# A new first stage for a fused cross-attention and feed-forward kernel

## What was changed

Only the first stages are rewritten; from step 1 on the attention and feed-forward work of a step is the same. The large loads are split and reordered: one sequence of x, the key weights, the context, the query weights; the rest of x, the value and dense weights and the bias rows come later. TensorE first runs 13 matmuls on a tile of ones. The first maxima of sequence 0 no longer come from the stacked bf16 scores. Queries are multiplied by a mask of one head at a time (half of the heads on VectorE, half on GpSimd), and 16 fp32 matmuls of these against the fp32 keys give the scores; the maxima go to the stack in two halves. The splitting and stacking of sequence 0 is done in pieces on four engines and two DMA queues, and the rows of ones are filled by a DMA. The keys and queries of sequence 1 are made between the first ten and the last six of these scores. The values of sequence 0, the statistics of x from sequence 2 on, the gating of the biases, and the magnitudes and rounding of the feed-forward weights move into steps 0 to 2. The maxima of sequence 1 start in unit 7 of step 0 rather than unit 2. The core of the diff, engine by engine (loads, GpSimd, ScalarE, VectorE, TensorE):

```diff
+FIRST = [0, 2, 4, 6, 1, 3, 5, 7, 8, 10, 12, 14, 9, 11, 13, 15]
...
-            sp.dma_start(w_sb[:, 1], wT[:, 1]).then_inc(s_wqk, 16)
+            sp.dma_start(x_sb[:, 0], x[0]).then_inc(s_x[0], 16)
+            sp.dma_start(w_sb[:, 1], wT[:, 1]).then_inc(s_wk, 16)
             load_ctx(0)
-            sp.dma_start(x_sb[:, :, :], x.rearrange("b q d -> q b d")).then_inc(s_x, 16)
-            sp.dma_start(col_sb[:, :, :], cols).then_inc(s_col, 16)
-            sp.dma_start(w_sb[:, 0], wT[:, 0]).then_inc(s_wqk, 16)
+            sp.dma_start(w_sb[:, 0], wT[:, 0]).then_inc(s_wq, 16)
+            sp.dma_start(x_sb[:, 1], x[1]).then_inc(s_x[1], 16)
             load_ctx(1)
-            sp.dma_start(w_sb[:, 2:4], wT[:, 2:4]).then_inc(s_wvd, 16)
-            sp.dma_start(row_sb[:, :], rows.partition_broadcast(P)).then_inc(s_row, 16)
+            sp.dma_start(w_sb[:, 2], wT[:, 2]).then_inc(s_wv, 16)
+            def first_stack():
+                def k_rows(part):
+                    for t in rows_of(part, 0):
+                        sp.dma_start(stk_k[t:TR:NT, 0].rearrange("d h k -> d (h k)"), parts[:, part, 0:CH * LK]
+                                     ).then_inc(stacked[0], 16)
+                sp.wait_ge(k0_part, 2)
+                k_rows(0)
+                sp.wait_ge(k0_part1, 2)
+                k_rows(1)
+                sp.wait_ge(k0_part2, 2)
+                k_rows(2)
+                sp.wait_ge(p2_done, 1)
+                for t in rows_of(2, 1):
+                    sp.dma_start(stk_q[t:TR:NT, 0].rearrange("d h k -> d (h k)"), parts[:, 2, CH * LK:CH * KQ]
+                                 ).then_inc(stacked[0], 16)
+                sp.dma_start(row_sb[:, 0:R1], rows[0:R1].partition_broadcast(P)).then_inc(s_row, 16)
+                sp.dma_start(x_sb[:, 2:NB], x[2:NB].rearrange("b q d -> q b d")).then_inc(s_x[2], 16)
...
+            def first_masks(st):
+                gp.wait_ge(free[st.bank("Q")], st.before("Q") + 1)
+                gp.wait_ge(mask_made, 1)
+                q = kqf[:, 0, CH * LK:CH * KQ].rearrange("p (c q) -> p c q", c=CH)
+                for c in range(CH):
+                    nc.gpsimd.tensor_tensor(
+                        qm[:, HALF // 2:, c], q[:, None, c, 0:LQ].to_broadcast([P, HALF // 2, LQ]),
+                        head_mask[:, HALF // 2:, None].to_broadcast([P, HALF // 2, LQ]), ALU.mult
+                        ).then_inc(q_masked[1], 1)
+                    gp.wait_ge(q_masked[1], c + 1)
+            def first_q_split():
+                q = slice(CH * LK, CH * KQ)
+                nc.gpsimd.tensor_copy(parts[:, 0, q], kqf[:, 0, q]).then_inc(p0_done, 1)
+                gp.wait_ge(p0_done, 1)
+                nc.gpsimd.tensor_tensor(res[:, q], kqf[:, 0, q], parts[:, 0, q], ALU.subtract).then_inc(r1_done, 1)
+                gp.wait_ge(r1_done, 1)
+                nc.gpsimd.tensor_copy(parts[:, 1, q], res[:, q]).then_inc(p1_done, 1)
+                gp.wait_ge(p1_done, 1)
+                nc.gpsimd.tensor_tensor(parts[:, 2, q], res[:, q], parts[:, 1, q], ALU.subtract).then_inc(p2_done, 1)
...
+            def first_part0(st):
+                at_ = slice(LK, 2 * LK)
+                act.wait_ge(free[st.bank("K1")], st.before("K1") + 1)
+                nc.scalar.activation(parts[:, 0, at_], kqf[:, 0, at_], ACT.Copy).then_inc(k0_part, 1)
+            def first_part1(half):
+                act.wait_ge(k0_res, half + 1)
+                at_ = slice(half * LK, (half + 1) * LK)
+                nc.scalar.activation(parts[:, 1, at_], res[:, at_], ACT.Copy).then_inc(k0_part1, 1)
+            def first_q_rows(part):
+                act.wait_ge((p0_done, p1_done)[part], 1)
+                for t in rows_of(part, 1):
+                    act.dma_start(stk_q[t:TR:NT, 0].rearrange("d h k -> d (h k)"), parts[:, part, CH * LK:CH * KQ]
+                                  ).then_inc(stacked[0], 16)
+            def first_maxima(st, half):
+                name = "mTb" if half else "mTa"
+                ps = given(act, st, name).bitcast(BF16)
+                nc.scalar.activation(nmhT[:, half, :], ps[0:MR * HALF, 0:LQ], ACT.Copy
+                                     ).then_inc(free[st.bank(name)], 1)
+                act.wait_ge(free[st.bank(name)], st.before(name) + 1)
+                act.dma_start(stk_q[TR:TR + MR, 0, half * HALF:(half + 1) * HALF, 0:LQ], nmhT[:, half, :]
+                              ).then_inc(max_loaded[0] if half else first_max, 16)
...
+            def first_step(st):
+                k_evict(0, st, 0)
+                xT_evict(0, st)
+                first_part1(0)
+                k_evict(0, st, 1)
+                q_evict(0, st)
+                first_part0(st)
+                first_part1(1)
+                first_q_rows(0)
+                first_q_rows(1)
+            def second_step(st):
+                first_maxima(st, 0)
+                k_evict(1, st, 0)
+                k_evict(1, st, 1)
+                xT_evict(1, st)
+                q_evict(1, st)
+                part0(1, st)
...
+                    if b == 0 and u == 0:
+                        first_maxima(st, 1)
+                    if b == 0 and u == 1:
+                        part1(1)
+                        act.wait_ge(s_row, 16)
+                        nc.scalar.activation(tg[:, :], gates, ACT.Tanh).then_inc(tanh_done, 1)
+                    if b == 0 and u == WABS0_AT:
+                        magnitudes(0, w1_sb[:, :, :].rearrange("p c f -> p (c f)"), CH * F)
+                    if b == 1 and u == WABS1_AT:
+                        magnitudes(1, w2_sb[:, :, :].rearrange("p c f -> p (c f)"), FCH * D)
...
+            def first_maxes(lo, hi):
+                for at_ in range(lo, hi):
+                    s = FIRST[at_]
+                    dv.wait_ge(s_full, at_ + 1)
+                    V.reduce_max(mx[:, s:s + 1], ps_s[0:LQ, at_ % 3, 0:LK], AX_X).then_inc(s_read, 1)
+            def first_minus_max(half):
+                dv.wait_ge(s_read, HALF * (half + 1))
+                at_ = slice(half * HALF, (half + 1) * HALF)
+                link(V.tensor_scalar(nmh[:, half, 0, :], mx[:, at_], -1.0, None, ALU.mult))
+                V.scalar_tensor_tensor(out=nmh[:, half, 1, :], in0=mx[:, at_], scalar=-1.0, in1=nmh[:, half, 0, :],
+                                       op0=ALU.mult, op1=ALU.subtract).then_inc(nm0_ready, 1)
...
+            def first_masks(st):
+                dv.wait_ge(free[st.bank("Q")], st.before("Q") + 1)
+                q = kqf[:, 0, CH * LK:CH * KQ].rearrange("p (c q) -> p c q", c=CH)
+                for c in range(CH):
+                    V.tensor_tensor(qm[:, 0:HALF // 2, c], q[:, None, c, 0:LQ].to_broadcast([P, HALF // 2, LQ]),
+                                    head_mask[:, 0:HALF // 2, None].to_broadcast([P, HALF // 2, LQ]), ALU.mult
+                                    ).then_inc(q_masked[0], 1)
+            def first_part0(st):
+                dv.wait_ge(free[st.bank("K0")], st.before("K0") + 1)
+                V.tensor_copy(parts[:, 0, 0:LK], kqf[:, 0, 0:LK]).then_inc(k0_part, 1)
+            def first_residue(half):
+                dv.wait_ge(k0_part, half + 1)
+                at_ = slice(half * LK, (half + 1) * LK)
+                V.tensor_tensor(res[:, at_], kqf[:, 0, at_], parts[:, 0, at_], ALU.subtract).then_inc(k0_res, 1)
+            def first_part2(half):
+                dv.wait_ge(k0_part1, half + 1)
+                at_ = slice(half * LK, (half + 1) * LK)
+                V.tensor_tensor(parts[:, 2, at_], res[:, at_], parts[:, 1, at_], ALU.subtract).then_inc(k0_part2, 1)
+            def first_step(st):
+                stats(0, 1)
+                norm(0)
+                dv.wait_ge(ident_made, 1)
+                V.reduce_sum(head_mask[:, :], ident[:, :].rearrange("p (d h) -> p h d", h=HALF), AX_X
+                             ).then_inc(mask_made, 1)
+                dv.wait_ge(mask_made, 1)
+                first_part0(st)
+                first_residue(0)
+                stats(1, 2)
+                norm(1)
+                first_part2(0)
+                first_masks(st)
+                first_residue(1)
+                first_maxes(0, 1)
+                first_part2(1)
+                first_maxes(1, HALF)
+                first_minus_max(0)
+                first_maxes(HALF, NH)
+                first_minus_max(1)
+            def weight_scale(k, st):
+                ps = given(dv, st, f"ws{k}")
+                o = slice(k, k + 1)
+                V.tensor_scalar(wmean[:, o], ps[:, 0:1], 1.0 / (F * D), 1e-5, ALU.mult, ALU.max
+                                ).then_inc(free[st.bank(f"ws{k}")], 1)
+                dv.wait_ge(free[st.bank(f"ws{k}")], st.before(f"ws{k}") + 1)
+                if k == 0:
+                    link(V.tensor_copy(wdeq[:, o], wmean[:, o]))
+                else:
+                    link(V.tensor_tensor(wdeq[:, o], wmean[:, o], tg[:, 1:2], ALU.mult))
```

(148 more changed lines are left out.)

173 lines of the change are left out of this document (99 added, 74 removed).

## The program it belongs to

```python
x = x + tanh(g_xattn) * attention(layernorm(x), ctx)   # q, k, v, dense with biases, softmax over 361 keys
x = x + tanh(g_ffn) * ffn(layernorm(x))
# ffn: two "bit-linear" layers, 256 -> 1024 -> 256, with an exact gelu between them:
#   rmsnorm, rows rounded to 8 bits;  weights: w / mean|w| rounded and clipped to -1, 0, 1
```

## The kernel as it stood

| | before |
|---|---|
| time, median of 3 runs | 250.23 us (249.13 to 252.05) |
| the profiled execution, its own time | 249.76 us |
| its span in the trace | 247.9 us |
| TensorE matmul busy | 184.4 us (74%) |
| VectorE busy | 157.0 us (63%) |
| ScalarE busy | 135.3 us (55%) |
| GpSimd busy | 76.6 us (31%) |
| mean granted TensorE clock | 0.882 |
| transfers that the start needs | key or query weights 256 KB each, context of a sequence 361 KB, all of x 800 KB (100 KB a sequence) |

### One profiled run, no edit

How to read it: one execution, slowest core, us unless ns; L and a number is a source line. 1 busy time by engine, 2 the same in 40 slices (tenths; PEclk the granted TensorE clock), 3 DMA queues, 4 the chain that set the end, 5 groups by cost and what they waited for, 6 DMA issues and landing times.

```text
span 247.9 us, 4756 instructions
## 1 busy us (share of the span) xinstructions
PE 184.4 (74%) x1778; PEld 111.5 (45%) x1786; DVE 157.0 (63%) x457; ACT 135.3 (55%) x227; POOL 76.6 (31%) x66
## 2 busy tenths in 40 slices
PE   0095695899889959887988889798878988552403
PEld 0043531654556536455646556564553554330202
DVE  0080359447878786779687877877698866364340
ACT  0033453238146495958686785959585488732411
POOL 8803357526514301621170144016213002113010
PEclk9999555579999999999999999999997999975555
DMA  5932699404420630352053216103500000000000
GB/s 155 273 141 57 186 335 249 120 0 113 134 60 20 193 95 0 84 164 80 0 139 108 80 35 171 49 12 109 136 17 3 0 1 22 3 17 0 0 17 17
DMA packets 17969, 21.04 MB, mean 85 GB/s; under 512 B 2266, under 2 KB 16154, under 8 KB 17690
## 3 DMA queue, kind: packets, MB, share of 16 engines
q1 hardware_dynamic: 17946, 20.74, 29.9%
HBM read 7.84 MB, written 0.82 MB: 35 GB/s over the span
## 4 chain that ended last, share of the span: by engine, by line
PE 48%; ACT 15%; issue 15%; DVE 14%; DMA 5%; POOL 1%; POOLq 0%; SPq 0%; ACTq 0%; DVEq 0%
PE ps_o L884 10%; PE ps_m L835 7%; PE ps_m L815 7%; PE ps_t L865 6%; PE ps_s L847 5%; DVE mx L614 5%; DMA x_sb<-x 4%; PE ps_m L825 3%; PE ps_m L926 3%; ACT L506 3%; ACT pr L490 3%; ACT hg L506 2%; ACT parts L478 2%; PE ps_m L934 1%; PE ps_m L941 1%
## 5 line engine op out<-in xcount | busy, mean ns | idle before, releaser
L614 DVE TENSOR_REDUCE mx<-ps_s 100x1 f32<-100x361 f32 x128 | 60.6, 526 | 20.5 <-PE ps_s L847 20.4
L490 ACT ACTIVATE pr<-ps_t 128x400 f32<-128x400 f32 (+1 forms) x96 | 46.6, 501 | 28.8 <-PE ps_t L865 28.2
L884 PE MATMUL ps_o<-pr,va 128*32 128x100 f32 (+1 forms) x768 | 37.1, 266 | 10.6 <-ACT pr L490 10.6
L847 PE MATMUL ps_s<-stk_k,stk_q 96*128 96x361 bf16 x128 | 35.2, 350 | 1.3 <-DVE mx L614 1.1
L815 PE MATMUL ps_m<-ctx_sb,w_sb 128*128 128x361 f32 x64 | 26.4, 546 | 12.7 <-DMA w_sb<-wT 12.7
L865 PE MATMUL ps_t<-stk_q,stk_k 98*128 98x100 bf16 x384 | 32.8, 213 | 0.5 <-DMA stk_q<-nmT 0.5
L884 PEld LDWEIGHTS ps_o<-pr,va 128*32 128x32 f32 (+1 forms) x768 | 15.6, 109 | 30.1 <-issue 20.6
L407 POOL TENSOR_TENSOR xb<-x,b2g 100x256 f32<-100x256 f32 x8 | 5.9, 737 | 74.5 <-DVE mvf L666 74.5
L865 PEld LDWEIGHTS ps_t<-stk_q,stk_k 98*128 98x128 bf16 x384 | 22.0, 100 | 13.8 <-issue 5.9
L835 PE MATMUL ps_m<-w_sb,ctx_sb 128*128 128x256 f32 (+1 forms) x96 | 27.1, 423 | 1.0 <-ACT kqf L462 0.7
L386 POOL TENSOR_TENSOR res<-kqf,parts 128x978 f32<-128x978 f32 x8 | 16.5, 2058 | 28.1 <-ACT parts L478 28.1
(11 more groups left out here) (94 smaller groups left out, 278.5 us busy)
## 6 DMA issues: line engine op xcount, KB each, us to landing
stk_k<-parts SPq DMA_DIRECT2D x48, 180.5 KB, 2.9
stk_q<-parts SPq DMA_DIRECT2D x48, 64.0 KB, 2.4
ctx_sb<-ctxT SPq DMA_DIRECT2D x8, 361.0 KB, 3.1
w_sb<-w1T SPq DMA_DIRECT2D x1, 1024.0 KB, 5.2
w_sb<-w2T SPq DMA_DIRECT2D x1, 1024.0 KB, 7.8
row_sb<-rows SPq DMA_DIRECT2D x1, 897.0 KB, 12.3
x_sb<-x SPq DMA_DIRECT2D x1, 800.0 KB
out<-yo SPq DMA_DIRECT2D x8, 100.0 KB
```

The costliest lines, as they stand in the source:

```text
L490: nc.scalar.activation(pr[0:KEYS[c], u % 3, :], ps_t[0:KEYS[c], u % 2, 0:G * LQ], ACT.Exp, scale=SCALE).then_inc(exp_done, 1)
L614: V.reduce_max(mx[:, s:s + 1], ps_s[0:LQ, s % 3, 0:LK], AX_X).then_inc(s_read, 1)
L847: MM(ps_s[:, s % 3, 0:LK], stk_q[0:TR, b % RING, s, :], stk_k[0:TR, b % RING, s, :], start=True, stop=True).then_inc(s_full, 1)
L884: last = MM(ps_o[32 * j:32 * j + 32, g * LQ:(g + 1) * LQ], va[0:KEYS[c], b % 2, c, g * G + j, :], pr[0:KEYS[c], u % 3, j * LQ:(j + 1) * LQ ...
```

## Measured

New time over old: 1.0099, so slower.

| | before | changed |
|---|---|---|
| time, median of 20 runs each | 249.69 us | 252.42 us |
| ratio to before, 95% interval | 1 | 1.0099 (1.0068 to 1.013) |
| span of the profiled execution | 247.9 us | 250.6 us |
| TensorE matmul busy | 184.4 us | 197.8 us |
| VectorE busy | 157.0 us | 167.8 us |

What follows compares the result with a forecast made beforehand. The prediction took the fill, which attention of sequence 0 must wait for, as what the change shortens: 250.2 before, minus 17 for earlier attention, plus 3 given back, makes 236 us, 8 times in 10 between 229 and 243.

Steps and rivals of the forecast that it cites:

- The loads: Fill: 717 KB for the keys, 100 KB of x first, about 5 us; first key product near 7 instead of 12.65 us.
- The first maxima: Fill, sequence 0: first score product at about 13.5 us, then sixteen fp32 scores taking 10.5 us on TensorE.
- The start of attention: End of the fill: 13.5 + 10.5 + 4.5, first attention product at about 28.5 to 29 us, 17 us earlier.
- given back: ... I take 3 us: Steps 0 and 1: moved values of sequence 0, remaining statistics, weight sums and roundings cost 3 us.
- The rival that was named: Fill at half clock: scores and keys 30 instead of 15 us, attention near 44, about 254 us; slower given 0.03.

## Afterwards

### Why the prediction was wrong

**The main cause of the outcome: of 14.8 us that the new fill saves, step 0 gives back 10.7 and step 1 2.4.** The prediction was 236 us, between 229 and 243, against 250.2 before; 252.42 were measured. Attention begins at 31.09 us instead of 45.88, but step 0 takes 29.9 us instead of 19.2 and step 1 24.4 instead of 22.0; after that 1.7 us of the gain are left. Most of the loss in step 0 is an order of waits: TensorE idles 5.8 us there instead of 0.8, while the mean granted clock is 0.83 against 0.82 before. What shows it is that moving only the statistics of six sequences and two loads out of the way of step 0 shortened that step by 4.0 us and brought the kernel to 245.15 us, 2.5% under the kernel before, and that starting the maxima earlier as well shortened it by 6.4 us. (The profiled span with the statistics moved is 7.9 us shorter than that of the changed kernel; 3.2 us of it are there at the end of step 6, the other 4.7 came in step 7 and the tail, where the clock did not fall early.) The length of step 0 repeats: 29.9 us in two executions with the code of the changed kernel there, 19.2 and 19.0 with that of the kernel before, 23.5 and 23.3 with the statistics moved and the maxima earlier. And between two kernels that both keep their clock in step 7, by four spare matmuls put there, these two edits took the ratio to the kernel before from 0.9916 to 0.9704, about 5.3 us.

**The loads: right.** The prediction had the first keys near 7 us, since x no longer stands ahead of them. They start at 6.52.

**The first maxima: right in size, 1.3 us late in place.** Sixteen fp32 scores at 0.655 us were to take 10.5 us from 13.5 on. They began at 14.76 and took 8.00 us for ten and 3.65 for six, 11.65 together; the first ran at half clock (0.59 from 14.76 to 18.9 us), after TensorE had idled 3.7 us for the masks. VectorE made these masks only after the statistics and normalisation of sequence 1 (9.69 to 13.78 us), although the queries lay ready at 11.7.

**The start of attention: nearly right.** 28.5 to 29 us were predicted, 31.09 measured; 17 us of saving predicted, 14.8 measured.

**The step that failed: "given back: ... I take 3 us".** The prediction put the values of sequence 0, the remaining statistics, the weight sums and the roundings, which all move into steps 0 and 1, at 3 us together. That was a guess at their busy time, and it should have been an order of waits. The maxima of sequence 1, which the change starts in unit 7 of step 0 instead of unit 2, have no term in the sum. Measured, steps 0 and 1 give back 13.1 us. A step has twelve units on TensorE. In step 0 the terms are, by the traces:

- 2.2 us in units 0 to 2, where the values of sequence 0 now stand with 3.05 us of TensorE work. The kernel before ran these units at half clock (0.50), the changed one at full, which hides a part of the 3.05.
- 7.4 us from there to the values of sequence 1. Of these 3.6 are waits for a context load and for the normalised queries (xn) behind six statistics, and 1.1 a wait for VectorE, which itself waits 1.34 us for the weight sum. The key and query products take 0.4 more (5.63 us against 5.22); a part of them ran at half clock in both kernels. The other 2.3 lie in units in which the maxima, begun only at 48.34 us, pace TensorE, and in which the clock is at half (0.50 from 53.4 to 57.5 us).
- 1.1 us of half clock on the values of sequence 1 (3.10 us instead of 1.99).

The waits and the late maxima were shown by the runs. What the moved values cost is read from the traces alone; no run put them back. In step 1 the weight work has come in, and the clock is at 0.72 from 76 to 82 us. With the statistics moved, with the maxima earlier, and with both, step 1 took 22.98 us at a clock of 1.00, though these edits do not touch it. So about 1.0 of the 2.4 us comes without any loss of clock, and 1.4 is that stretch of half clock.

With the statistics moved, the maxima earlier and step 7 filled, the kernel took 243.5 us, 7 us under the kernel before and not the 14 that were predicted. Attention begins some 2 us later than predicted, and the moved values and weight work stay; how the rest divides was not tried.

**Why slower, and not just no faster.** The 1.0 us left after step 6 turns into a loss of 2.7 at the end: step 7 took 18.3 us against 15.5, and the tail 33.9 against 33.0. In step 7 this is TensorE's clock, at half from 206.6 us on in the changed kernel and from 216.7 in the profile before. Filling one idle of 1.10 us in step 7 with four matmuls brought step 7 back to 15.5 us and took the changed kernel from 1.0099 to 0.9916 of the kernel before. The same filling took the kernel before to 0.994 of itself, but step 7 is 15.46 us in its traces with and without it, so that gain is not shown to be this clock's. With both filled, the change is worth nothing that can be measured (0.2%, inside both intervals), and the fall of the clock turns that into a loss of 1%. How often it strikes either kernel, and why it came earlier in the changed one, is open. The same idle of 1.10 us stands at 203.4 us in the changed profile and at 204.4 in that of before, and only the first was followed by the fall within a few us. The Trainium skill, TensorE: Matmul & The Clock Gate, section What's actually happening, says of the rise of the clock at a kernel's start that its moment varies, because the monitor runs free of the kernel. Whether that lies behind the fall here is shown by no run.

**The rival that was named** in the prediction had the clock at half throughout the fill, attention near 44 us and 254 us in all. Its time was close by luck, its place was wrong: the fill ran at a mean granted clock of 0.95. Half clock came in step 0, after the idle stretch, in step 1 and in step 7, and in step 0 no more of it than before (0.83 against 0.82).

### What to carry to other kernels

Work that leaves a start-up stage goes somewhere: follow it into the program order of each engine there, and look for the first instruction of the critical engine that now stands behind it. Six statistics of 2 us in all and a chain of small operations held up a step of 29.9 us by 4.0 us, together with two loads, because one transpose, ahead of all attention of that unit in TensorE's order, needed the last of them. In an idle stretch of the stage before, the same operations cost little or nothing: attention began at 31.68, 32.28 and 31.01 us in the three kernels that had them there, against 31.09 to 31.28 in the three that had not. And where the result is within a few us, compare the clock of both kernels at their ends before calling the difference one of the change.

### What the runs showed of the hardware

The granted clock at the start of a profile is not what the matmuls show: in the kernel before it reads 1.00 from 12 to 18 us, while eight key records take 5.15 us there and the next eight, at 20.17 us, 2.62. Four such records take 2.74 us at 49.13, where the clock reads 0.50. In step 7 of the changed kernel the clock fell at 206.6 us after a stretch (202 to 206) in which TensorE was busy 2.90 of 4.00 us, with 1.10 us as the longest idle. The kernel before has the same stretch at 203 to 207, with the same 2.90 us and the same idle, and its clock stayed at full until 216.7. Such a fall cost 2.8 us in step 7 of a 250 us kernel, which is as much as the whole measured difference.

A shorter stretch of half clock stood in step 1 of the changed kernel (0.72 from 76 to 82 us; 24.4 us for the step instead of 22.98) and in step 2 of two kernels whose edits touch only the fill and step 0 (24.43 us at 0.93, where 22.77 is the length at 1.00).
